# Transposing the expert stage's tokens by strided loads and VectorE, with GpSimd writing their low part

### What is the reference?

```python
def ffn(x, gate_w, w_gate, w_up, w_down):      # x: 2048 x 512 after a layer norm
    routing = softmax(xt @ gate_w.T)           # 2048 x 32
    top_w, top_idx = top_k(routing, 8)
    full_w = scatter(top_w, top_idx) / sum
    g = silu(einsum('th,ehi->eti', xt, w_gate))   # 32 experts, 512 x 192 each
    u = einsum('th,ehi->eti', xt, w_up)
    y = einsum('eti,eih->eth', g * u, w_down)
    return einsum('eth,te->th', y, full_w)
x = x + xattn(layernorm(x), ctx)
x = x + ffn(layernorm(x))
```

### What does the change do?

The rows of a tile are loaded by four DMAs of 32 partitions each, in pieces of 128 numbers, and a fifth for the routing weights and the token number, all from SyncE. VectorE then transposes 32x32 blocks, which leaves the whole tile transposed in SBUF, with the rows of a chunk in another order; the gate and up weights are laid out in that order before the launch, in one array, and so are the down weights. ScalarE makes the high part and GpSimd the low part from the copy in SBUF; GpSimd makes it for the tile four places ahead of the one that it adds. The loads of an expert's weights become two, issued by ScalarE two tiles after the expert before began to be split. The fill of the padding rows stands earlier in SyncE's program.

```diff
+            def load_tile(eight, k):
...
+                    sp.wait_ge(S["act_ready"], SLOTS * (eight + n - 1) + i + 1)
+                rows = x_sorted[bass.ds(row, P), :]
+                for g in range(HC):
+                    sp.dma_start(xg[G * g:G * g + G, i, :].rearrange("t (b f) -> t b f", b=HC),
+                                 rows[:, g * P:(g + 1) * P].rearrange("(b t) f -> t b f", t=G)).then_inc(xg_loaded[i], 16)
+                sp.dma_start(xw[:, i, :], rows[:, H:RW]).then_inc(xg_loaded[i], 16)
...
+            def xT_lo_part(j, s):
+                pool.wait_ge(S["xT_hi_ready"], j + 1)
+                pool.tensor_tensor(xT_lo[:, s, :], xb[:, s, :], xT_hi[:, s, :].bitcast(F32), ALU.subtract).then_inc(S["xT_lo_ready"], 1)
...
-            run_tiles(pool, add_tile)
+            def ffn(eight, k):
+
+                xT_lo_part(SLOTS * eight + k + 4, k % 2)
+                add_tile(eight, k)
+
+            for k in range(4):
+                xT_lo_part(k, k % 2)
+            run_tiles(pool, ffn)
...
+            def load_coming_raw(regs):
+
+                e, h = split_at(act_e, regs)
+                with act_e.If(e > 1):
+                    with act_e.If(e < E - 2):
+                        wait_apart(act_e, "act_passed", (S["gate_up_ready"], e + 1), (S["down_ready"], e + 1), (S["raw_loaded"], 32 * e + 64))
+                        act_e.reg_alu(coming_reg, regs[1], 2, ALU.add)
+                        load_raw(act_e, act_e.snap(coming_reg, min_val=0, max_val=E - 1), h)
...
             def xT_hi_part(j, s):
-                act_e.wait_ge(S["xT_done"], j + 1)
-                act_e.activation(xT_hi[:, s, :], bank[s][:], ACT.Copy).then_inc(S["xT_hi_ready"], 1)
+                act_e.wait_ge(S["xT_ready"], j + 1)
+                act_e.activation(xT_hi[:, s, :], xb[:, s, :], ACT.Copy).then_inc(S["xT_hi_ready"], 1)
...
-            def xT_lo_part(j, s):
-                dve.wait_ge(S["xT_hi_ready"], j + 1)
-                dve.tensor_tensor(xT_lo[:, s, :], bank[s][:], xT_hi[:, s, :].bitcast(F32), ALU.subtract).then_inc(S["xT_lo_ready"], 1)
+            def transpose_x(eight, k):
+
+                n, i = divmod(k, SLOTS)
+                if not is_before(eight, k, 2):
+                    dve.wait_ge(S["xT_lo_ready"], SLOTS * eight + k - 1)
+                dve.wait_ge(xg_loaded[i], 16 * LOADS * (eight + n + 1))
+                dve.transpose(xb[:, i % 2, :].rearrange("p (c b t) -> p b c t", c=HC, b=HC), xg[:, i, :]).then_inc(S["xT_ready"], 1)
...
             def ffn(eight, k):
                 j = SLOTS * eight + k
                 s, o = k % 2, 1 - k % 2
+                transpose_x(eight, k + 2)
...
-            def transpose_x(eight, k):
-
-                n, i = divmod(k, SLOTS)
-                pe.wait_ge(xg_loaded[i], 16 * (eight + n) + 16)
-                for c in range(HC):
-                    m = pe.transpose(bank[i % 2][:, c * P:(c + 1) * P], xg[:, i, c * P:(c + 1) * P], ident[:])
-                m.then_inc(S["xT_done"], 1)
...
                 m.then_inc(S["gu_done"], 1)
-                transpose_x(eight, k + 2)
```

More of the change, by code:

```diff
@@ L36, in build @@
 def build(nc, x, ctx2, theta_w, theta_b, phi_w, phi_b, g_w, g_b, gamma, beta, out_w, out_b,
-          gate_w, w_gate, w_up, w_down, out):
+          gate_w, w_gate_up, w_down, out):
     NB, D, T = x.shape
     L = theta_w.shape[0]
-    E, H, I = w_gate.shape
+    E, HC, _, I = w_gate_up.shape
+    H, I = HC * P, I // 2
     U = D // P
@@ L43, in build @@
     TC = T // P
-    HC = H // P
     I2 = I - P
@@ L49, in build @@
     LATE = 6
+    RAW_AFTER = 2
     assert L == P and H == T
@@ L55, in build @@
     LEAST = TOK * TOPK // P
-    AHEAD = 5
     SLOTS = 8
-    FIRST = TOPK
-    assert FIRST <= SLOTS
+    G = 32
+    LOADS = HC + 1
+    assert TOPK == SLOTS and G * HC == P
     NTX = NT + SLOTS
@@ L115, in build @@
         y_sb = ctx_all[:, 0:4, :]
-        xg = x_all[:, 0:9, :].rearrange("p g t -> p (g t)")[:, 0:SLOTS * RW].rearrange("p (s w) -> p s w", s=SLOTS)
+        xg = x_all[:, 0:SLOTS, :]
+        xb = x_all[:, SLOTS:SLOTS + 2, :]
+        xw = x_all[:, SLOTS + 2, 0:SLOTS * (E + 1)].rearrange("p (s w) -> p s w", s=SLOTS)
         sil = probT[:, 0:2, 0:I]
@@ L187, in build @@
         next_expert = sb("next_expert", [1, NTX], I32)
-        act_needs = sb("act_needs", [1, NTX, 3], I32)
+        act_needs = sb("act_needs", [1, NTX, 2], I32)
         dve_needs = sb("dve_needs", [1, NTX, 3], I32)
@@ L211, in build @@
         turn_cmp_ready turns_ready row_f_ready rows_ready split_found tables_ready
-        gate_up_hi gate_up_ready down_hi down_ready xT_done xT_hi_ready xT_lo_ready gu_done sil_ready act_ready
+        gate_up_hi gate_up_ready down_hi down_ready xT_ready xT_hi_ready xT_lo_ready gu_done sil_ready act_ready
         actT_done aT_hi_ready aT_lo_ready y_done y_evac dve_passed pool_passed act_passed sp_passed""".split()
@@ L291, in split_at, with split_registers, load_raw @@
             return eng.snap(e, min_val=0, max_val=E - 1), eng.snap(h, min_val=0, max_val=1)
-        def split_registers(eng):
-            return [[eng.alloc_register(f"split_{part}{s}") for part in ("found", "expert", "half")] for s in range(2)]
+        def split_registers(eng, sets=2):
+            return [[eng.alloc_register(f"split_{part}{s}") for part in ("found", "expert", "half")] for s in range(sets)]
+        def load_raw(eng, e, s):
+            eng.dma_start(w_raw[:, s, 0:GU_END].rearrange("p (c i) -> p c i", c=HC),
+                          w_gate_up[bass.ds(e, 1), :, :, :].rearrange("a c p i -> p (a c) i")).then_inc(S["raw_loaded"], 16)
+            eng.dma_start(w_raw[:, s, GU_END:WCOLS].rearrange("p (c h) -> p c h", h=H),
+                          w_down[bass.ds(e, 1), :, :, :].rearrange("a c p h -> p (a c) h")).then_inc(S["raw_loaded"], 16)
         @block.sync
@@ L300, in load_batch @@
                 sp.dma_start(ctx_all[:, bass.ds(U * b, U), :], ctx_v[:, bass.ds(U * b, U), :]).then_inc(S["batch_loaded"], 16)
[L302 to L309, removed]
             def store_rows(b):
@@ L318, in _ @@
             load_batch(1)
-            load_raw(0, 0)
+            load_raw(sp, 0, 0)
             sp.wait_ge(S["batch_loaded"], 64)
             load_batch(2)
-            sp.wait_ge(S["raw_loaded"], 80)
-            load_raw(1, 1)
+            sp.wait_ge(S["raw_loaded"], 32)
+            load_raw(sp, 1, 1)
             sp.wait_ge(S["batch_loaded"], 96)
             load_batch(3)
+            sp.wait_ge(S["const_ready"], 7)
+            sp.dma_start(x_sorted[0:SPARE, :].rearrange("(e r) h -> r e h", e=E)[0:P],
+                         pad_rows[:].rearrange("p (a h) -> p a h", a=1).to_broadcast([P, E, RW])).then_inc(S["pad_zeroed"], 16)
+            sp.dma_start(x_sorted[SPARE:SPARE + P, :], pad_rows[:]).then_inc(S["pad_zeroed"], 16)
             with sp.Fori(4, NB) as b:
@@ L331, in _ @@
                 store_rows(b - 4)
[L333 to L336, removed]
             def load_early(e):
@@ L341, in load_early @@
                 sp.wait_ge(S["down_ready"], e - 1)
-                sp.wait_ge(S["raw_loaded"], 80 * e)
-                load_raw(e, e % 2)
+                sp.wait_ge(S["raw_loaded"], 32 * e)
+                load_raw(sp, e, e % 2)
             with sp.Fori(NB - 4, NB - 2) as b:
@@ L358, in _ @@
                 sp.wait_ge(S[f"scattered{u}"], 16 * (TOPK * (NB - 1) - LATE * u))
-            row_reg = sp.alloc_register("x_row_first")
-            for k in range(FIRST):
-                sp.reg_load(row_reg, x_row[0:1, k:k + 1])
+            row_reg = sp.alloc_register("x_row")
+            def load_tile(eight, k):
+                n, i = divmod(k, SLOTS)
+                sp.reg_load(row_reg, x_row[0:1, bass.ds(SLOTS * eight + k, 1)])
                 row = sp.snap(row_reg, min_val=0, max_val=SPARE)
[L363 to L369, removed]
+                if is_before(eight, k, TOPK):
+                    sp.wait_ge(last_scattered[TOPK - 1 - k], 16 * (U + (TOPK - 1 - k < LATE)))
+                else:
+                    sp.wait_ge(S["act_ready"], SLOTS * (eight + n - 1) + i + 1)
[4 more added lines that the diff above has]
+                sp.dma_start(xw[:, i, :], rows[:, H:RW]).then_inc(xg_loaded[i], 16)
+            for k in range(SLOTS + 4):
+                load_tile(0, k)
+            sp.wait_ge(S["tables_ready"], 1)
+            turns = load_turns(sp)
+            with sp.Fori(1, NT // SLOTS) as eight:
+                with sp.If(2 * eight < turns):
+                    for k in range(4, 8):
+                        load_tile(eight, k)
+                with sp.If(2 * eight + 1 < turns):
+                    for k in range(8, 12):
+                        load_tile(eight, k)
             wait_added(sp, "sp_passed")
@@ L500, in split_down_hi @@
             def split_down_hi(e, h):
-                wait_apart(act_e, "act_passed", (S["raw_loaded"], 80 * (e + 1)))
```

(75 more changed lines are left out.)

### Where does the old version spend its time?

One profiled execution on the slowest core, in us unless ns is written; L12 is line 12 of the kernel. 1 busy time (PEld: TensorE's weight loads), 2 busy tenths in 40 slices (PEclk: granted clock), 3 DMA queues, 4 the chain that ended last, 5 costly groups with the idle time before them and its releaser, 6 DMA issues.

```text
span 804.4 us, 19798 instructions
## 1 busy us (share of the span) xinstructions
PE 759.2 (94%) x4239; PEld 645.4 (80%) x4240; DVE 482.1 (60%) x1319; ACT 451.5 (56%) x1021; POOL 355.9 (44%) x294
## 2 busy tenths in 40 slices
PE   7999997978599999999999999999999999999994
PEld 5565554556489999999999999999999999999993
DVE  4588885867535555565555555556655565555552
ACT  2775545552235656666555565666566665556642
POOL 1007777677663434333433434333334333443333
PEclk9999999998889999999999999999999999999998
DMA  8327889997899999999899989999999989999876
GB/s 285 115 79 278 295 308 353 372 369 275 310 275 212 208 209 201 200 202 233 174 208 240 204 174 240 205 215 206 206 242 230 202 200 216 239 200 207 147 140 105
DMA packets 108647, 180.52 MB, mean 224 GB/s; under 512 B 10416, under 2 KB 43952, under 8 KB 108624
## 3 DMA queue, kind: packets, MB, share of 16 engines
q0 software_dynamic: 30976, 73.48, 41.4%
q1 hardware_dynamic: 55600, 66.24, 26.5%
q10 hardware_dynamic: 22048, 40.54, 21.2%
HBM read 93.09 MB, written 87.13 MB: 224 GB/s over the span
## 4 chain that ended last, share of the span: by engine, by line
PE 79%; POOL 7%; DMA 4%; issue 4%; DVE 2%; ACT 2%; ACTq 1%; POOLq 0%; DVEq 0%; SPq 0%
PE bank L1207 12%; PE bank L1208 12%; PE bank L1211 12%; PE bank L1161 8%; POOL x_sorted L403 7%; PE bank L1184 4%; PE bank L1185 4%; PE bank L1186 4%; PE bank L1187 4%; PE bank L1188 4%; DMA x_sorted<-xn_kept,slots 2%; PE bank L1031 2%; PE bank L1168 2%; PE bank L1167 2%; PE bank L1097 2%
## 5 line engine op out<-in xcount | busy, mean ns | idle before, releaser
L448 POOL DMA_INDIRECT out_dram<-ctx_all,tile_token x144 | 223.4, 1552 | 339.9 <-ACT ctx_all L605 201.6
L1207 PE MATMUL bank<-w_hi,xT_hi 128*128 x576 | 196.3, 341 | 2.8 <-ACT xT_hi L592 1.6
L1208 PE MATMUL bank<-w_lo,xT_hi 128*128 x576 | 194.4, 338 | 0.0
L403 POOL DMA_INDIRECT x_sorted<-xn_kept,slots x112 | 113.5, 1014 | 95.7 <-issue 88.3
L613 ACT ACTIVATE probT<-bank 128x192 f32<-128x192 f32 x144 | 47.2, 328 | 146.7 <-PE bank L1211 145.9
L1211 PE MATMUL bank<-w_hi,xT_lo 128*128 x576 | 124.1, 336 | 0.0
L605 ACT ACTIVATE ctx_all<-bank 128x512 f32<-128x512 f32 x144 | 86.1, 598 | 64.9 <-PE bank L1188 64.8
L1207 PEld LDWEIGHTS bank<-w_hi,xT_hi 128*128 128x128 f32 x576 | 108.8, 189 | 15.2 <-issue 9.4
L1208 PEld LDWEIGHTS bank<-w_lo,xT_hi 128*128 128x128 f32 x576 | 108.9, 189 | 4.4
L939 DVE TENSOR_TENSOR xT_lo<-bank,xT_hi 128x512 fp32r<-128x512 f32 x146 | 100.4, 688 | 18.5 <-ACT xT_hi L592 17.9
L1211 PEld LDWEIGHTS bank<-w_hi,xT_lo 128*128 128x128 f32 x576 | 102.5, 189 | 0.0
(11 more groups left out here) (200 smaller groups left out, 1171.7 us busy)
## 6 DMA issues: line engine op xcount, KB each, us to landing
x_all<-x_sorted ACTq DMA_DIRECT2D x141, 272.5 KB, 4.6
w_raw<-in_L_ffn_w_gate_dram SPq DMA_DIRECT2D x32, 384.0 KB
w_raw<-in_L_ffn_w_up_dram SPq DMA_DIRECT2D x32, 384.0 KB
x_sorted<-pad_rows SPq DMA_DIRECT2D x1, 8720.0 KB, 57.6
w_raw<-in_L_ffn_w_down_dram SPq DMA_DIRECT2D x32, 256.0 KB
w_raw<-in_L_ffn_w_down_dram SPq DMA_DIRECT2D x64, 128.0 KB
x_all<-in_x_dram SPq DMA_DIRECT2D x8, 512.0 KB, 4.8
ctx_all<-in_ctx_dram SPq DMA_DIRECT2D x8, 512.0 KB, 6.4
```

The lines of the kernel that those rows point to most:

```text
L403: pool.indirect_dma_start(out=x_sorted, out_offset=bass.IndirectOffsetOnAxis(ap=to[:, u, k:k + 1], axis=0), in_=rows[:, u, :], in_offset=N ...
L448: pool.indirect_dma_start(out=out, out_offset=bass.IndirectOffsetOnAxis(ap=tile_token[:, k:k + 1], axis=0), in_=y_sb[:, i, :], in_offset=N ...
L1207: pe.matmul(out_gu, xT_hi[:, s, c * P:(c + 1) * P], gate_up(w_hi, c), start=(c == 0), stop=False)
L1208: pe.matmul(out_gu, xT_hi[:, s, c * P:(c + 1) * P], gate_up(w_lo, c), start=False, stop=False)
```

### How long did it take before?

| | before |
|---|---|
| median of 3 runs | 808.51 us |
| the profiled execution | 806.49 us |
| its span in the trace | 804.4 us |
| PE busy | 759.2 us (94%) |
| DVE busy | 482.1 us (60%) |
| ACT busy | 451.5 us (56%) |
| POOL busy | 355.9 us (44%) |
| granted TensorE clock, mean | 0.981 |
| DMA, mean over the span | 224 GB/s |

### What was predicted before the run?

GpSimd was to set the pace in the expert stage: 552 us for 32 experts plus 32 us for longer landings, against TensorE's 564 us before, so +20 us; forecast 826 us, range 765 to 868.

### Faster or slower?

Change in run time: +10.9%.

The changed kernel takes 897.9 us, the median of 10 runs (892.66 to 904.81), against 808.99 us before in the same session: a ratio of 1.109, with a 95% interval of 1.105 to 1.113. The profiled execution spans 900.4 us.

The account below looks back on a forecast made before the run.

Parts of the forecast that it names:

- Taking the transposes off TensorE is worth 63 us: Expert stage: four transposes of x take TensorE 0.44 us a tile; removing them over 144 tiles saves 63 us.
- GpSimd becomes the engine that sets the pace: Expert stage: half-idle GpSimd, given the subtractions, sets the pace, and nearly all of the 63 us is lost.
- the size of GpSimd's terms: Per expert: 4.5 x 1.55 + 3.5 x (0.30 + 1.1) + 5.37 = 17.2 us; 552 us for 32 experts.
- The subtraction takes 1.1 us: GpSimd, before every add: a 128x512 subtraction, estimated at 1.1 us from a fill and a cast.
- 640 pieces a tile lengthen the landing: Tile loads go from 128 pieces to 640; if every landing wait grows by 1 us, 32 us come back.
- VectorE's transposes replace its subtraction at about the same length: On VectorE, the transposes take the place of the subtraction at about equal length and stay hidden.

### Why the direction was right and the size wrong

- **Main cause.** The changed kernel took 897.9 us against 809.0 because each tile's subtraction stands in GpSimd's program order behind the wait for all earlier adds to land, at each expert's first tile (the boundary), and TensorE then waits for the subtraction, 81.0 us in all. With four target buffers in place of one, so that this wait went away while GpSimd kept every subtraction, the kernel took 771.3 us (the sum of the four buffers is left out of that). With the subtraction on VectorE and the wait left in place it took 796.1 us. Either cut between the wait and the subtraction alone takes away the loss of 89 us: both runs lie below the 806.8 us of before in their session, the second by 1.6% only.
- **"Taking the transposes off TensorE is worth 63 us": right for a tile, but no run got it back whole.** Away from the boundaries, with the subtraction on VectorE, a tile takes TensorE 3.47 us (503.26 to 506.73) in place of 3.92. With four targets the kernel is 35 us under the 806.8 us of before in its session: from the first add to the last it is 41 us shorter (520.6 against 561.4 us), and the stage's first add comes 6 us later. The same 3,655 matmuls kept TensorE busy for 749.6 us in the changed kernel and 711.0 us with four targets: the 38.6 us go with the lower clock after standstills (0.54 granted in the 3.7 us after one of them, 17 such stretches between 289 and 840 us; with four targets there is none in the stage before its end). Another 69 us are direct waits for the low part, 81.0 against 11.8 us. The two make 108 of the 131 us between the two traces' spans (900.4 and 769.2).
- **"GpSimd becomes the engine that sets the pace": right.** In the changed kernel GpSimd stands still for 0.18 us on average before an add away from the boundaries, against 1.51 us before, and for 5.26 us at a boundary: it works or waits for a landing, and for hardly anything else. Its gaps from one add's start to the next, 8.75 us on average at the 31 boundaries and 3.38 at the 112 others, make 650 us from the first add to the last, against 562 us before (7.03 and 3.07), where TensorE set the pace. That is the whole loss of 89 us.
- **The step that failed is the size of GpSimd's terms**, priced at 552 us and 584 us with the longer landing. I took 1.55 + 5.37 + 1 = 7.92 us from the last add of an expert to the next one's first, and 1.55 + 0.30 + 1.1 = 2.95 us elsewhere. They measured 8.75 and 3.38: 31 x 0.83 + 112 x 0.43 = 74 us more, about the miss of 72 us between 826 and 897.9. One add and one subtraction in a row take 3.05 us (502.03 to 505.08), close to the estimate. Two things were missed. Where VectorE splits an expert's weights, an add that starts beside it is held: 46 of the 144 adds lasted 2.35 to 3.06 us in place of 1.55, 49 us in all, and 24 of the 112 gaps are near 4.4 us, as from 508.13 to 512.51. And where the next weights' loads were issued before a held add had ended, at 21 of the 31 boundaries, the gap was 9.28 to 11.31 us, against 7.25 and 7.28 us after a held add with no loads and 5.81 to 6.52 us after an add that was not held.
- **The subtraction and VectorE get in each other's way.** VectorE's splitting of an expert's weights reads two tensors in SBUF, and so does GpSimd's subtraction. The two VectorE instructions took 1.76 and 1.23 us before and 2.30 and 2.02 us, on average, in the changed kernel. One that started at 511.14, while GpSimd subtracted from 510.49 to 512.35, took 2.30 us, and so ended 1.09 us after the subtraction, nearly its full length without company. The rule for this is in the Trainium skill, page "SBUF — State Buffer", section "Who interferes with whom": a VectorE instruction with two SBUF inputs contends with a GpSimd instruction that reads SBUF, over a shared pair of ports that is an exclusive lock, and the order of issue decides which of them is blocked. The trace agrees: with four targets, where VectorE starts first (507.58, 1.76 us), it keeps its length, and the subtraction that starts at 508.05 takes 2.43 us.
- **"The subtraction takes 1.1 us": too short.** Free of company it takes 1.28 us (with four targets, started at 516.29 as 1.29 us); started within the add's record it shows 1.86. The Trainium skill, page "GPSIMD Engine Reference", section "3.1 Elementwise — side-by-side cycle accounting", gives an add of two f32 tensors of 2048 elements as 1.96 times VectorE's time; this case shows 1.28 against VectorE's 0.69, 1.9 times.
- **"640 pieces a tile lengthen the landing": wrong where it counts.** The landing did grow, from a median of 5.8 us over all adds to 7.5, and to about 8.6 at the boundaries. With 128 pieces of 2 KB the median fell to 4.9 us, but the boundary landings still took 8.7 us and the kernel 885.8 us. With the weights issued a tile later the gap at the boundary fell from 8.75 to 6.54 us and TensorE's wait for the low part from 81.0 to 17.3 us, so at the boundary the trace puts the growth down to the held adds and to the weights' loads issued meanwhile. That run still took 885.4 us, since ScalarE then stood waiting for weights; what the kernel would take with neither delay stays open.
- **"VectorE's transposes replace its subtraction at about the same length": right**, 0.712 against 0.688 us.

The held adds also meet ScalarE's copy of a tile into the buffer that the adds read, but that isn't what holds them: 13 of the 98 adds of 1.55 us started while such a copy ran, and 23 of the 46 held ones didn't.

### What carries over to other kernels?

Before work is moved to an engine because it is half idle, look at what its idle time is: half of GpSimd's before its adds (170 of 340 us) was one wait of about 5.5 us at each expert, and whatever comes behind a wait in program order inherits it, even though its own inputs are long there. Price the move by the longest gap between two of the moved instructions, not by the sum of busy times, and compare that gap with how far ahead its buffers let it run: two buffers here, so about two tiles, whatever number stands in the loop. If the wait only guards a memory conflict, look at what removing the conflict would give (here four targets, 771.3 us without the sum that they need in the end). And look at what the other engines run beside each instruction that is moved or delayed: here adds were held by VectorE's splitting, and the loads of weights were then issued before the held adds had ended.

### What was not expected of the hardware?

- GpSimd's indirect adds are held up by VectorE instructions with two inputs in SBUF: 46 of 46 that started beside one ended 1.41 to 1.44 us after it. With the subtraction on VectorE, 20 adds that started beside it were lengthened in the same way, to between 1.72 and 2.09 us.
- The row loads in 640 pieces cost little: 885.8 us with whole rows against 897.9 us, although the DMA row stands mostly at seven to nine tenths in both.
- After a standstill of 3.5 us TensorE ran the next 3.7 us at a granted 0.54. Such stretches came 17 times between 289 and 840 us, and TensorE was busy 38.6 us longer than with four targets for the same matmuls.
